# The last 64 rows of h multiplied with all 128 rows of the array

## Chip, cores, metric

One Trainium2 chip, one core. The metric is device microseconds of one execution of the program. Three runs of the kernel before took 818.82, 819.70 and 819.85 us.

## What is computed

The kernel is a cross attention followed by a feed-forward layer in which each row of x goes through one shared expert and one of seven routed ones. B = 16 batches of 100 rows, C = 256, an expert has I = 704 hidden columns. The change touches only the last product of each expert, `... @ w2.T`:

```python
def _swiglu(h, w1, w2, w3):
    return jax.nn.silu(h @ w1.T) * (h @ w3.T) @ w2.T

shared_out = _swiglu(x, sw1, sw2, sw3)
for e in range(n_experts):                 # 7
    y = _swiglu(xf, ew1[e], ew2[e], ew3[e])
    w = jnp.where(sel == e, p, 0.0)        # top 1 of the sigmoid router
    switched = switched + w[:, None] * y
return 0.5 / total_weight * shared_out + switched / total_weight
```

The 704 hidden columns lie on the 128 partitions as IC = 6 blocks: five of 128 and one of IR = 64. The weights of this product are stored with zeros in the rows 704 to 767.

## The kernel before

**Shared stage.** After the attention, x (normalised, transposed) is multiplied with the shared expert in four chunks c of CHB = 4 batches (CHN = 400 columns). TensorE computes gate and up per block m (`shared_up`, L811), ScalarE takes silu (`silu_of`, L1063), VectorE multiplies (`mult_h`, L1352), ScalarE rounds the product to fp32r (`round_h`, L1071, tile h_hi), VectorE subtracts for the remainder (`rest_of_h`, L1358, tile h_lo). `shared_down` (L854) then computes, for each of the chunk's four batches j, 18 matmuls: six blocks m times (h_lo, w_hi), (h_hi, w_lo), (h_hi, w_hi). For m = 5 each reads 64 rows. For j = 0 each block waits for `h_ready`. VectorE adds each batch into x_sb (`shared_acc`, L1481). TensorE starts the down product of a chunk after the up product of the next chunk's first block, so it has work while h is finished. The first blocks of chunk 0 are computed while the last steps of the attention still run; the functions `after(it, u)` on each engine place them, with u counting the steps (PER = 16 in the last round).

**Routing.** After chunk 0's down product, `count_tokens` (L862) counts the rows per expert; VectorE works out places (`pos`) in chunk 1; GpSimd then scatters the 16 batches to DRAM with 16 indirect DMAs (L548), and SyncE loads the sorted rows, 128 to a tile (L420, tile xs).

**Routed stage.** 15 tiles in this data. For tile t TensorE does in this order: transpose xs of tile t + 1 (L879), the up product of t (L904, 18 matmuls), the down product of tile t - 1 (`w_ex`, hT_rt; L915), the transposes of h of t (L923). The down product is in fp32 and runs as 12 matmul instructions, two for each block m; the last two read 64 rows. The expert's up weights are split for each tile: ScalarE rounds both halves (`split_up`, L1130, w_up_hi), VectorE subtracts for the first half and GpSimd for the second (L1577, L563, w_up_lo); their waits are `rw_split` and `rw_split_last`. VectorE also brings the next tile in (`tile_in_T`: meta_in L1568, xsT_hi L1570, xsT_lo L1572), multiplies h (L1613, L1614) and finishes the tile before (`finish`, L1595 to L1598, tile idx); GpSimd adds y_out into the output with an indirect DMA (`add_tile`, L554). From tile 13 on GpSimd waits for each such DMA to land before it goes on.

Before chunk 3, VectorE runs `tile_in_T(0, 0)` and then, behind a register load of tile 0's expert, `split_up(0)`, all ahead of chunk 3's rest_of_h and mult_h; GpSimd runs its own split of tile 0 as soon as the 16 scatters have landed. mult_h(3, 1) is what TensorE's shared_up(3, 3) waits for, since two PSUM banks alternate.

Of the kernel before, what the change touches and what calls it, by code (L numbers as in the profile page):

```python
# [15 lines left out]
B, LQ, C = 16, 100, 256  # L16
# [6 lines left out]
CC = C // 128  # L23
# [25 lines left out]
IC = 6  # L49
IM = (IC - 1) * 128  # L50
IR = I - IM
# [6 lines left out]
W13 = 2 * I  # L58
# [3 lines left out]
CHN = CHB * LQ  # L62
# [33 lines left out]
def build(nc, x, ylay, wq, wkv, wproj, bproj, eye, router, rbias, experts, consts, out):  # L96
    xs_dram = nc.dram_tensor("xs_dram", (NTX * T, XW), F32, kind="Internal").ap()
    with ExitStack() as ctx:
        def sb(name, shape, dt=F32):
            return ctx.enter_context(nc.sbuf_tensor(name, shape, dt))  # L100
# [49 lines left out]
        zeros = sb("zeros", [128, XW])  # L150
# [30 lines left out]
        h_hi = sb("h_hi", [128, IC, CHN], F32R)  # L181
        h_lo = sb("h_lo", [128, IC, CHN], F32R)
# [6 lines left out]
        w_ex = sb("w_ex", [128, E, WROW])  # L189
# [33 lines left out]
        hT_rt = [hT_flat[:, I + IC * T * i:I + IC * T * (i + 1)].rearrange("p (m q) -> p m q", m=IC) for i in range(2)]  # L223


        ps = ctx.enter_context(nc.psum_tensor("ps", [128, 8, 512], F32))
# [54 lines left out]
        def expert_of(eng, t):  # L281
            return eng.value_load(tile_ex[0:1, bass.ds(t, 1)], min_val=0, max_val=E - 1)

        def wait_late(eng, e):

            with eng.If(e > EARLY - 1):
                eng.wait_ge(ld_late, 16 * (E - EARLY))
# [4 lines left out]
        def past(t, n):  # L292

            return not isinstance(t, int) or t > n
# [64 lines left out]
        def gate_bank(c, m):  # L359

            return (6, 0, 2, 0, 2, 6)[m] if static(c) and c == 0 else 2 * (m % 2)
# [224 lines left out]
        def _(pe):  # L586
# [61 lines left out]
            for k in range(CC):  # L648
                for b in range(2):
                    last = pe.transpose(ps_y[:, (2 * k + b) * LQ:(2 * k + b + 1) * LQ], xn[:, b, k * 128:(k + 1) * 128], ident[:LQ, :LQ])  # L650
# [193 lines left out]
            def shared_down(c):  # L844

                for j in range(CHB):
                    if past(c, 0) or j > 1:
                        pe.wait_ge(xacc_ready, c * CHB + j - 1)
                    parts = [(h, w, m) for m in range(IC) for h, w in ((h_lo, w_hi_row), (h_hi, w_lo_row), (h_hi, w_hi_row))]
                    for i, (h, w, m) in enumerate(parts):  # L850
                        rows = 128 if m < IC - 1 else IR
                        if j == 0 and i % 3 == 0:
                            pe.wait_ge(h_ready, c * IC + m + 1)
                        last = pe.matmul(ps[:LQ, 4 + j % 2, 0:C], h[:rows, m, j * LQ:(j + 1) * LQ],  # L854
                                         w[:rows, CC * W13 + m * C:CC * W13 + (m + 1) * C], start=i == 0, stop=i == len(parts) - 1)
                    last.then_inc(down_ready, 1)

            def count_tokens():
# [16 lines left out]
            def transpose_tile(t, par):  # L875

                pe.wait_ge(xs_loaded[par], 8 * (t - par) + 16)
                for k in range(CC):
                    last = pe.transpose(ps[:, 6, k * T:(k + 1) * T], xs[:, par, k * 128:(k + 1) * 128], ident[:])  # L879
                last.then_inc(xsT_in_psum, 1)  # L880
# [10 lines left out]
            def routed(t, par, last=False):  # L891
                if not last:
                    transpose_tile(t + 1, 1 - par)

                    if past(t, 0):
                        pe.wait_ge(rh_ready, t)
                    pe.wait_ge(xsT_ready, t + 1)
                    for lo in range(0, W13, 512):
                        n = min(512, W13 - lo)
                        parts = [(xx, w, k) for xx, w in ((xsT_hi, w_up_lo), (xsT_lo, w_up_hi), (xsT_hi, w_up_hi)) for k in range(CC)]  # L900
                        for i, (xx, w, k) in enumerate(parts):
                            if lo == 0 and i < CC:
                                pe.wait_ge((rw_split, rw_split_last)[k], t + 1)
                            mm = pe.matmul(ps[:, lo // 512, lo % 512:lo % 512 + n], xx[:, par, k, :], w[par][:, k * W13 + lo:k * W13 + lo + n], start=i == 0, stop=i == len(parts) - 1)  # L904
                    mm.then_inc(rgu_in_psum, 1)
                if past(t, 0):

                    e = expert_of(pe, t - 1)
                    wait_late(pe, e)
                    pe.wait_ge(rhT_ready, t)  # L910
                    if past(t, 1):
                        pe.wait_ge(ry_ready, t - 1)
                    for m in range(IC):
                        rows = 128 if m < IC - 1 else IR
                        mm = pe.matmul(ps[:, 5, 0:C], hT_rt[1 - par][:rows, m, :],  # L915
                                       w_ex[:rows, bass.ds(e, 1), CC * W13 + m * C:CC * W13 + (m + 1) * C].rearrange("p o n -> p (o n)"), start=m == 0, stop=m == IC - 1)
                    mm.then_inc(ry_in_psum, 1)
                if not last:

                    pe.wait_ge(rh_ready, t + 1)  # L920
                    for m in range(IC):
                        cols = 128 if m < IC - 1 else IR
                        mm = pe.transpose(ps[:cols, 3 + m // 4, (m % 4) * T:(m % 4 + 1) * T], h_rt[:, m * 128:m * 128 + cols], ident[:])  # L923
                    mm.then_inc(rhT_in_psum, 1)
# [256 lines left out]
        def _(dve):  # L1181
# [153 lines left out]
            def rest_of_shared(i):  # L1335

                dve.wait_ge(wsh_hi_ready, i + 1)
                dve.tensor_tensor(shared_part(w_lo_row, i), shared_part(w_sh, i), shared_part(w_hi_row, i).bitcast(F32), ALU.subtract).then_inc(wsh_ready, 1)
# [6 lines left out]
            def mult_h(c, m):  # L1345

                i = c * IC + m
                rows = 128 if m < IC - 1 else IR
                bank = gate_bank(c, m)
                up = ps[:, bank + 1, 0:CHN] if m < IC - 1 else ps[IR:128, bank, 0:CHN]  # L1350
                dve.wait_ge(silu_ready, i + 1)
                dve.tensor_tensor(h_raw[:rows, m % 2], silu_c[:rows], up, ALU.mult).then_inc(h_raw_ready, 1)  # L1352

            def rest_of_h(c, m):

                rows = 128 if m < IC - 1 else IR
                dve.wait_ge(h_hi_ready, c * IC + m + 1)
                dve.tensor_tensor(h_lo[:rows, m, :], h_raw[:rows, m % 2], h_hi[:rows, m, :].bitcast(F32), ALU.subtract).then_inc(h_ready, 1)  # L1358
# [72 lines left out]
            def normalise_x1(b):  # L1431

                dve.wait_ge(rstd_ready, b + 4)
                dve.wait_ge(xt_ready, b + 3)
                dve.wait_ge(xnT_ready, b + 3)
                normalise(b, 1, x1n_ready)
# [3 lines left out]
            def after(it, u):  # L1440

                if u == PER - 1:
                    normalise_x1(last_b - 1)
                if u == PER:
                    mult_h(0, 0)
                    rest_of_h(0, 0)
                if u == PER + 1:
                    mult_h(0, 1)
                    rest_of_shared(3)
                    rest_of_h(0, 1)  # L1450
                    mult_h(0, 2)
# [122 lines left out]
            def split_up(t, e, par):  # L1574

                dve.wait_ge(rw_hi_ready, CC * t + 1)
                dve.tensor_tensor(w_up_lo[par][:, 0:W13], up_part(e, 0), w_up_hi[par][:, 0:W13].bitcast(F32), ALU.subtract).then_inc(rw_split, 1)  # L1577
# [5 lines left out]
            e = expert_of(dve, 0)  # L1583
# [5 lines left out]
            def finish(t, par):  # L1589
# [7 lines left out]
                dve.wait_ge(idx_ready, t)  # L1597
                dve.scalar_tensor_tensor(idx[:, o:o + 1], meta[:, o, 1:2], -1.0, idx_f[:, o, 0:1], ALU.add, ALU.add).then_inc(ry_ready, 1)  # L1598

            def routed(t, par, last=False):  # L1600
                if last:
                    finish(t, par)
                    return
                tile_in_T(t + 1, 1 - par)
                if not past(t, 0):
                    e = expert_of(dve, 0)
                    with dve.If(e > EARLY - 1):
                        split_up(0, e, 0)
                if past(t, 0):
                    split_up(t + 1, expert_of(dve, t + 1), 1 - par)  # L1610

                dve.wait_ge(rsilu_ready, t + 1)
                dve.tensor_tensor(h_rt[:, 0:IM], silu[:, 0:IM], ps_flat[:, IM:2 * IM], ALU.mult)  # L1613
                dve.tensor_tensor(h_rt[:, IM:I], silu[:, IM:I], ps_flat[:, 2 * IM + IR:W13], ALU.mult).then_inc(rh_ready, 1)  # L1614
                if past(t, 0):
                    finish(t, par)
                else:

                    dve.wait_ge(base_stored, 16 * CHUNKS)
                    split_up(1, expert_of(dve, 1), 1)  # L1620
# [43 lines left out]
```

## Time and profile before

| what | value |
|---|---|
| median of 3 runs | 819.7 us (818.82 to 819.85) |
| profiled execution | 818.86 us, span of the core 817.1 us |
| mean granted TensorE clock | 0.991 of 2.4 GHz |
| TensorE matmul busy | 786.6 us, 96% of the span |
| VectorE, ScalarE, GpSimd busy | 479.0, 419.6, 442.6 us |
| chain that ended last | PE 88%, DVE 3%, issue 2%, ACT 2%, DMA 2%, POOL 2% |
| of that chain, down products | L854 5%, L915 4% |

The profiled execution is 1.76 us longer than its span. The attention ends at about 600 us of the span, the shared stage runs until 683 us, the routed stage until about 806 us; what follows is the last additions into the output. Times in rows are microseconds from the start of the span.

### The profile page before, as it was taken

What the parts mean: (1) busy time and instruction counts of PE and PEld (TensorE: products, weight loads), DVE (VectorE), ACT (ScalarE), POOL (GpSimd) and SP (SyncE); (2) the same over time, 40 slices, a digit from 0 to 9 for tenths busy, and PEclk for the clock granted to TensorE, in tenths of its full rate; (3) what the DMA queues carried; (4) which work ended last, traced back from release to release, by engine and by line L of the source; (5) the groups of instructions that cost most, each with busy time, mean ns of one, the idle gap of its engine ahead of it and who ended that gap; (6) DMA issues with size and microseconds to landing.
All of it is one profiled execution on the core that took longest, in us unless ns stands there. A gap on an engine that the chain in (4) does not pass through costs nothing.

```text
span 817.1 us, 17299 instructions
## 1 busy us (share of the span) xinstructions
PE 786.6 (96%) x6106; PEld 664.4 (81%) x6107; DVE 479.0 (59%) x1028; ACT 419.6 (51%) x1109; POOL 442.6 (54%) x533
## 2 busy tenths in 40 slices
PE   8899999999999999999999999999999997999994
PEld 6778888888888888888888888888889986888873
DVE  3677656656565665656566565567776444455552
ACT  5555555555555555555555555555654333455651
POOL 3566656565565656556565656655500711566663
PEclk9999999999999999999999999999999999999997
DMA  8370000000000000000000000000061314812211
GB/s 288 130 211 19 2 20 2 19 3 15 18 0 18 0 18 2 17 18 0 18 0 18 2 19 1 2 1 2 1 282 68 92 50 180 315 29 32 35 15 18
DMA packets 18800, 40.48 MB, mean 50 GB/s; under 512 B 2396, under 2 KB 14180, under 8 KB 17732
## 3 DMA queue, kind: packets, MB, share of 16 engines
q1 hardware_dynamic: 15428, 36.23, 13.0%
q0 software_dynamic: 3184, 3.30, 2.5%
q10 hardware_dynamic: 144, 0.37, 0.2%
q8 instruction: 27, 0.44, 0.2%
q14 instruction: 17, 0.14, 0.1%
HBM read 32.06 MB, written 8.16 MB: 49 GB/s over the span
## 4 chain that ended last, share of the span: by engine, by line
PE 88%; DVE 3%; issue 2%; ACT 2%; DMA 2%; POOL 2%; DVEq 0%; POOLq 0%; ACTq 0%
PE ps L619 11%; PE ps L751 11%; PE ps L606 10%; PE ps L721 9%; PE ps L697 8%; PE ps L904 7%; PE ps L735 6%; PE ps L591 6%; PE ps L854 5%; PE ps L915 4%; PE ps L625 4%; PE ps L811 4%; PE ps L611 1%; PE ps L923 1%; DMA out<-y_out,idx 1%
## 5 line engine op out<-in xcount | busy, mean ns | idle before, releaser
L515 POOL TENSOR_TENSOR probs<-probs,rinv 100x722 f32<-100x722 f32 x128 | 178.4, 1393 | 197.5 <-DVE rinv L1266 197.4
L1255 DVE TENSOR_REDUCE nmax<-ps 100x2 f32<-100x722 f32 x128 | 116.3, 909 | 116.8 <-PE ps L697 116.5
L999 ACT ACTIVATE probs<-ps,nmax 100x361 f32<-100x361 f32 x256 | 141.5, 559 | 66.2 <-DVE nmax L1255 66.2
L965 ACT ACTIVATE v_sb<-ps 121x512 f32<-121x512 f32 x96 | 57.3, 598 | 163.4 <-PE ps L625 163.4
L751 PE MATMUL ps<-ident,probs 100*121 100x100 f32 x768 | 106.4, 275 | 0.0
L751 PEld LDWEIGHTS ps<-ident,probs 100*121 100x121 f32 x768 | 95.3, 186 | 7.9
L1277 DVE COPY pT<-ps 121x600 f32<-121x600 f32 x128 | 98.3, 768 | 2.5 <-PE ps L751 2.3
L563 POOL TENSOR_TENSOR w_up_lo<-w_ex,w_up_hi 128x1408 fp32r<-128x1408 f32 x16 | 53.5, 3342 | 55.9 <-DMA out<-x_sb 27.1
L721 PEld LDWEIGHTS ps<-pT,v_sb 121*64 121x64 f32 x1536 | 67.6, 137 | 16.6 <-issue 15.9
L721 PE MATMUL ps<-pT,v_sb 121*64 121x100 f32 x1536 | 80.0, 253 | 0.4 <-ACT v_sb L965 0.3
L1266 DVE RECIPROCAL rinv<-rsum 100x2 f32<-100x2 f32 x128 | 21.3, 166 | 98.9 <-ACT probs L999 98.5
L949 ACT ACTIVATE kT_hi<-ps 128x362 fp32r<-128x362 f32 x128 | 60.0, 469 | 33.7 <-PE ps L611 33.7
L1228 DVE TENSOR_TENSOR kT_lo<-ps,kT_hi 128x362 fp32r<-128x362 f32 x128 | 67.0, 524 | 1.0 <-ACT kT_hi L949 1.0
L500 POOL TENSOR_TENSOR q_hi<-q_raw,one 128x100 fp32r<-128x100 f32 x128 | 47.0, 367 | 24.5 <-ACT q_raw L955 18.2
L697 PE MATMUL ps<-kT_hi,q_lo 64*100 64x362 f32 x256 | 55.7, 336 | 1.5 <-ACT probs L999 0.7
L502 POOL TENSOR_TENSOR q_lo<-q_raw,q_hi 128x100 fp32r<-128x100 f32 x128 | 51.0, 398 | 10.0
L591 PE MATMUL ps<-xnT,wq_sb 128*128 (+1 forms) x256 | 54.0, 336 | 1.6 <-ACT xnT L989 1.6
L611 PE MATMUL ps<-yb_ll,w_hi 64*128 64x362 f32 x128 | 54.6, 430 | 0.0
L697 PE MATMUL ps<-kT_lo,q_hi 64*100 64x362 f32 x256 | 52.8, 324 | 0.0
L697 PE MATMUL ps<-kT_hi,q_hi 64*100 64x362 f32 x256 | 52.5, 320 | 0.0
L999 ACT ACTIVATION_READ_ACCUMULATOR probs<-ps,nmax 100x1 f32 x256 | 50.4, 197 | 0.0
L625 PE MATMUL ps<-w_hi,yb_ll 64*121 64x512 f32 x96 | 46.6, 490 | 0.0
(182 smaller groups left out, 1904.7 us busy)
## 6 DMA issues: line engine op xcount, KB each, us to landing
w_ex<-experts SPq DMA_DIRECT2D x7, 2176.0 KB, 13.8
y_raw<-ylay SPq DMA_DIRECT2D x15, 364.0 KB, 3.1
xs_dram<-zeros SPq DMA_DIRECT2D x1, 2838.0 KB, 19.6
w_sh<-experts SPq DMA_DIRECT2D x1, 2176.0 KB, 9.3
xs<-xs_dram SPq DMA_DIRECT2D x16, 129.0 KB, 2.1
out<-x_sb SPq DMA_DIRECT2D x4, 400.0 KB
w_sh<-wkv SPq DMA_DIRECT2D x3, 512.0 KB, 8.2
x_sb<-x SPq DMA_DIRECT2D x3, 400.0 KB
```

Of the source, the lines that this page charges most:

```text
L515: pool.tensor_tensor(probs[:, buf, :, 0:LKV], probs[:, buf, :, 0:LKV], rinv[:, buf, :].unsqueeze(2).broadcast_to([LQ, 2, LKV]), ALU.mult). ...
L591: last = pe.matmul(acc, wq_sb[:, k, cols], xnT[:, k, bass.ds(it * TWO, TWO)], start=k == 0, stop=k == CC - 1)
L606: pe.matmul(acc[:, 0:LKE], w[:, KEY, a, cols], y[:, par, 0:LKE], start=i == 0, stop=False)
L619: pe.matmul(acc[:KT, :], y[:, par, rows], w[:, VALUE, a, cols], start=m == 0, stop=False)
L625: pe.matmul(acc[:KT, :], yb_ll[half_of_rows, par, rows], w_hi[half_of_rows, VALUE, 1, cols], start=False, stop=True).then_inc(v_in_psum, 1)
L697: last = pe.matmul(ps_s[:LQ, h, 0:LKE], qq[rows, buf, :], kk[rows, buf, :], start=m == 0, stop=m == 2)
L721: last = pe.matmul(ps_o[64 * h:64 * h + 64, i * LQ:(i + 1) * LQ], v_sb[:, j, cols], pT[:, i, j, h, :], start=j == 0, stop=j == NKT - 1)
L751: last = pe.transpose(ps_t[:KT, h, j * LQ:(j + 1) * LQ], probs[:, 1 - buf, h, j * KT:(j + 1) * KT], ident[:LQ, :LQ])
L999: last = act.activation(probs[:, buf, h, 0:LKV], ps_s[:LQ, h, 0:LKV], ACT.Exp, bias=nmax[:, buf, h:h + 1], scale=1.0, accum_out=rsum[:, bu ...
L1228: dve.tensor_tensor(kT_lo[:, g % 2, :], acc[:, 0:LKE], kT_hi[:, g % 2, :].bitcast(F32), ALU.subtract).then_inc(kq_lo_ready, 1)
L1255: dve.tensor_reduce(nmax[:, buf, :], ps_s[:LQ, :, 0:LKV], AX.X, ALU.max, negate=True).then_inc(nmax_ready, 1)
L1277: dve.tensor_copy(pT[:, 1 - buf, :, :, :].rearrange("p j h q -> p h j q"), ps_t[:KT, :, 0:NKT * LQ].rearrange("p h (j q) -> p h j q", j=NK ...
```

## The change

In both down products the slice `[:rows]` is dropped, so the block m = 5 too reads 128 rows of h and of the weights. For that the rows 64 to 127 of that block are set to zero once: in h_hi and h_lo by two copies of 64 x 400 elements from a tile of zeros, in the two buffers hT_rt by two memsets of 64 x 128. What is written to these blocks later still covers rows 0 to 63 alone.

```diff
@@ shared_down
                     for i, (h, w, m) in enumerate(parts):
-                        rows = 128 if m < IC - 1 else IR
                         if j == 0 and i % 3 == 0:
                             pe.wait_ge(h_ready, c * IC + m + 1)
-                        last = pe.matmul(ps[:LQ, 4 + j % 2, 0:C], h[:rows, m, j * LQ:(j + 1) * LQ],
-                                         w[:rows, CC * W13 + m * C:CC * W13 + (m + 1) * C], start=i == 0, stop=i == len(parts) - 1)
+                        last = pe.matmul(ps[:LQ, 4 + j % 2, 0:C], h[:, m, j * LQ:(j + 1) * LQ],
+                                         w[:, CC * W13 + m * C:CC * W13 + (m + 1) * C], start=i == 0, stop=i == len(parts) - 1)
@@ routed, on TensorE
                     for m in range(IC):
-                        rows = 128 if m < IC - 1 else IR
-                        mm = pe.matmul(ps[:, 5, 0:C], hT_rt[1 - par][:rows, m, :],
-                                       w_ex[:rows, bass.ds(e, 1), CC * W13 + m * C:CC * W13 + (m + 1) * C].rearrange("p o n -> p (o n)"), start=m == 0, stop=m == IC - 1)
+                        mm = pe.matmul(ps[:, 5, 0:C], hT_rt[1 - par][:, m, :],
+                                       w_ex[:, bass.ds(e, 1), CC * W13 + m * C:CC * W13 + (m + 1) * C].rearrange("p o n -> p (o n)"), start=m == 0, stop=m == IC - 1)
@@ after(it, u) on VectorE
                 if u == PER:
+                    for h in (h_hi, h_lo):
+                        dve.tensor_copy(h[IR:128, IC - 1, :].rearrange("p (a q) -> p a q", a=2), zeros[IR:128, 0:CHN // 2].unsqueeze(1).broadcast_to([128 - IR, 2, CHN // 2]))
                     mult_h(0, 0)
                     rest_of_h(0, 0)
@@ on VectorE, ahead of the routed tiles
+            for i in range(2):
+                dve.memset(hT_rt[i][IR:128, IC - 1, :], 0.0)
```

The number and order of TensorE's instructions stay the same. VectorE gets four more. At the end of the attention (the last copy of transposed probabilities, then the first product of h), VectorE's rows before are:

```order
L1338 TENSOR_TENSOR w_lo<-w_sh,w_hi 128x2x640 [waits wsh_hi_ready]
L1277 COPY pT<-ps 121x2x3x100 [waits pT_in_psum]
L1352 TENSOR_TENSOR hT<-hT,ps 128x400 [waits silu_ready]
L1358 TENSOR_TENSOR h_lo<-hT,h_hi 128x400 [waits h_hi_ready]
L1281 TENSOR_TENSOR o_lo<-ps,o_hi 128x200 [waits o_hi_ready]
```

and now (line numbers of the changed kernel are lower by two here):

```order
L1336 TENSOR_TENSOR w_lo<-w_sh,w_hi 128x2x640 [waits wsh_hi_ready]
L1275 COPY pT<-ps 121x2x3x100 [waits pT_in_psum]
L1444 CAST h_hi<-zeros 64x400
L1444 CAST h_lo<-zeros 64x400
L1350 TENSOR_TENSOR hT<-hT,ps 128x400 [waits silu_ready]
L1356 TENSOR_TENSOR h_lo<-hT,h_hi 128x400 [waits h_hi_ready]
L1279 TENSOR_TENSOR o_lo<-ps,o_hi 128x200 [waits o_hi_ready]
```

The two copies stand between the copy of the last probabilities and mult_h(0, 0). Between the shared and the routed stage VectorE had, after the last four additions into x_sb:

```order
L1481 SCALAR_TENSOR_TENSOR x_sb<-ps,small,x_sb 100x256 [waits down_ready] x4
L279 TENSOR_LOAD tiles_used [waits tiles_known]
L279 ISA x2
L1568 COPY meta_in<-xs 128x2 [waits xsT_in_psum]
L1570 CAST xsT_hi<-ps 128x256
```

and now:

```order
L1481 SCALAR_TENSOR_TENSOR x_sb<-ps,small,x_sb 100x256 [waits down_ready] x4
L1601 MEMSET hT 64x128 x2
L279 TENSOR_LOAD tiles_used [waits tiles_known]
L279 ISA x2
L1568 COPY meta_in<-xs 128x2 [waits xsT_in_psum]
L1570 CAST xsT_hi<-ps 128x256
```

The two memsets (tile hT, the buffers hT_rt) stand ahead of the load of the number of tiles.

## Rows read from the trace of the kernel before

**Rows 1.** Chain that ended last, 655 to 696 us: start, us, what.

```profile
661.79 0.08 DVE meta_in L1568
...
663.67 1.63 DVE w_up_lo L1577
...
666.32 4.60 PE ps L811 x24
...
674.43 0.58 DVE h_lo L1358
...
683.02 0.63 issue
```

**Rows 2.** Timeline of TensorE, shared down product; brackets: idle before, releaser.

```profile
675.90 0.28 PE L854 MATMUL ps<-w_hi,h_hi 128*100 128x256 f32 x1
...
677.31 0.28 PE L854 MATMUL ps<-w_hi,h_hi 128*100 128x256 f32 x1
677.52 0.36 PE L854 MATMUL ps<-w_hi,h_lo 64*100 64x256 f32 x1
...
678.24 0.28 PE L854 MATMUL ps<-w_lo,h_hi 128*100 128x256 f32 x1
```

**Rows 3.** Timeline of the routed stage, 735 to 746 us, TensorE and GpSimd.

```profile
736.43 2.95 PE L915 MATMUL ps<-w_ex,hT 128*128 x12
...
739.31 0.87 PE L923 MATMUL ps<-ident,hT 128*128 128x128 f32 x6
...
740.02 0.38 PE L879 MATMUL ps<-ident,xs 128*128 128x128 f32 x2
...
744.02 3.33 POOL L563 TENSOR_TENSOR w_up_lo<-w_ex,w_up_hi 128x1408 fp32r<-128x1408 f32 x1 [1.52 <-ACT w_up_hi L1130]
744.08 2.10 PE L915 MATMUL ps<-w_ex,hT 128*128 x9
```

**Rows 4.** Timeline of VectorE and TensorE at the end of the attention.

```profile
590.89 0.56 DVE L1352 TENSOR_TENSOR hT<-hT,ps 128x400 f32<-128x400 f32 x1
...
594.05 0.37 DVE L1281 TENSOR_TENSOR o_lo<-ps,o_hi 128x200 fp32r<-128x200 f32 x1 [1.42 <-ACT o_hi L1016]
...
600.34 0.36 PE L675 MATMUL ps<-ident,hT 100*128 100x100 f32 x2 [0.95 <-DVE hT L1209]
```

**Rows 5.** Timeline of VectorE, shared stage: copies and casts.

```profile
617.71 0.16 DVE L1502 COPY cum<-cum 100x7 f32<-100x7 f32 x1
...
622.35 0.18 DVE L1502 COPY cum<-cum 100x56 f32<-100x56 f32 x1
...
661.77 0.42 DVE L1570 CAST xsT_hi<-ps 128x256 fp32r<-128x256 f32 x1
```

**Rows 6.** Timeline of GpSimd and VectorE around splits of the weights.

```profile
657.80 3.21 POOL L563 TENSOR_TENSOR w_up_lo<-w_ex,w_up_hi 128x1408 fp32r<-128x1408 f32 x1 [3.35 <-issue]
...
688.10 3.16 POOL L563 TENSOR_TENSOR w_up_lo<-w_ex,w_up_hi 128x1408 fp32r<-128x1408 f32 x1 [27.10 <-DMA out<-x_sb]
...
689.78 2.97 DVE L1577 TENSOR_TENSOR w_up_lo<-w_ex,w_up_hi 128x1408 fp32r<-128x1408 f32 x1
```

**Rows 7.** Line L1202: ns min/median/max, first and last start us, forms.

```profile
L1202 DVE TENSOR_SCALAR rstd<-mv x3: 170/170/404, 7.0 to 74.6; 100x2 f32<-100x2 f32 x2, 100x12 f32<-100x12 f32 x1
```

**Rows 8.** Timeline of the DMA queue of SyncE.

```profile
656.22 0.84 SPq L420 DMA_DIRECT2D xs<-xs_dram  x2
```

**Rows 9.** Chain that ended last, from 690 us: the last tiles.

```profile
785.82 0.17 DVE idx L1598
...
791.40 3.17 POOL w_up_lo L563
...
801.98 1.23 DVE idx L1598
...
809.25 1.56 POOL out L554
```

**Rows 10.** Busy time by engine in one stretch; then granted clock, DMA.

```profile
692.70:696.00 3.30, 3.11 (x7) 2.51 (x8) 2.50 (x5) 1.57 (x2) 1.54 (x1) 0.50 1.01 433
```

## The prediction

> **What bounds the kernel now.** I first read the chain that ended last: TensorE holds 88% of it, so a matmul that starts earlier moves the end unless something else is late. Then its pieces where the change acts. In chunk 3 the chain leaves TensorE: it goes over VectorE's meta_in, the split of tile 0's weights (663.67) and mult_h, until TensorE resumes at 666.32; it leaves again for h_lo of the last block (674.43), and between the stages it is 0.63 of waiting for the last addition into x_sb [rows 1]. In the last two tiles it leaves TensorE for good: an addition DMA, a GpSimd split, another DMA, and so on to the last L554 at 809.25 [rows 9]. Then the timeline of TensorE inside a down product, for what a 64-row block costs.
>
> **The 64-row blocks in the shared down product.** Twelve steps between matmuls of 128 rows, from 675.90 to 677.31, take 1.41 us, 0.118 each. The next five, from 677.31 to 678.24, lead into the three 64-row matmuls and out again to the second 128-row one; they take 0.93, not 0.59: 0.34 more [rows 2]. The delay stands on entering (0.21 instead of 0.12), on the matmul after it, and the same on leaving. The 64 rows save nothing, as 0.118 apart is also the pace among themselves. There are 16 such blocks. In chunks 0 to 2 all 12 lie on the path: 4.0 us (a little under 12 x 0.34, since the last of a chunk leads into other work). In chunk 3 entering the first is hidden behind the wait for h_lo (674.43 to 675.0), leaving the last behind the wait for the addition [rows 1]: two whole and two halves, 1.0 us.
>
> **In the routed tiles.** Nine 128-row instructions, 744.08 with 2.10 busy, step by (2.10 - 0.38) / 8 = 0.215, 0.38 being the duration of one. The twelve of a whole down product would then take 2.58 to the next instruction; the transposes start 739.31 - 736.43 = 2.88 later. These step by (0.87 - 0.27) / 5 = 0.12 where the two of xs step by 0.38 - 0.27 = 0.11, so they lose 0.05 more in total [rows 3]. Together 0.35 a tile, of which 0.2 before the down product's end and 0.15 behind it.
>
> The Trainium skill (TensorEngine Tiling (Array Packing), Key Properties) says that changing the tiling mode, not only the tile, drains the engine. By that rule the whole excess goes when all rows are used, and a drain that another cause makes would stay. The rows agree with it: the excess is there on entering and on leaving, and it is alike for 3 and for 2 matmuls inside.
>
> **How much of it the routed stage keeps.** The period is 744.08 - 736.43 = 7.65. GpSimd's split, on which the second matmul of the next up product waits, ends at 747.35; the xs transposes come at 740.02 + 7.65 = 747.67 and that matmul some 0.45 later. So 0.7 us of slack stand against 0.35, and the split's own chain starts from the transposes' end and moves with them [rows 3]. Kept. But at the end only what is gained up to idx at 785.82 counts: from there DMA landings and GpSimd's splits follow one another to 809.25; even idx at 801.98 takes 1.23, until the split ends [rows 9]. 785.82 lies behind the 12th of 15 down products: 11 x 0.35 + 0.2 = 4.0 us. The memsets fall where VectorE waits for TensorE (the 0.63 of issue and the xs transposes [rows 1]); without that cover they would cost some 0.3, but tile 0's h comes 5 us later, so nothing.
>
> **The two copies.** They stand ahead of mult_h(0, 0) at 590.89. It starts right behind the copy of pT, while its silu was ready before. ScalarE's rounding, one more rounding, silu and o_hi follow it; VectorE waits 1.42 for that o_hi, and from 594.05 works without a pause up to the statistics of the last batch, which end in L1209 and in TensorE's wait of 0.95 for it at 600.34 [rows 4]. I see no slack on this way, so the copies cost their full length. No row shows this operation. From below: copies within SBUF of 7 and of 56 elements take 0.16 and 0.18, so 0.4 ns an element and 0.32 for 400. From above: a cast of 256 from PSUM takes 0.42; with its rise over the 0.16 of the small copy, 1 ns an element, 0.57 [rows 5]. Two of them: 0.64 to 1.1. A gain is excluded, as VectorE is not free there. Source and destination lie in SBUF, as in the first rows, and neighbours overlap a little, so I take 0.6.
>
> **What is late next: VectorE before chunk 3.** TensorE reaches chunk 3 by 4.0 - 0.6 = 3.4 us earlier. The sorted rows do not: their scatter starts from the counts behind chunk 0, so only 1.3 - 0.6 = 0.7 earlier. xs was ordered at 656.22 [rows 8] and lands about 2 us later, so at 657.6 now, and TensorE comes at 657.8: no wait. But GpSimd's split, 657.80 to 661.01, hangs on the same scatter and moves to 657.1 to 660.3. Before, VectorE's meta_in (661.79 in the chain) came just after its end; now it would be due at 658.3, in the middle. Does GpSimd's instruction hold it? Rows: L1577 with its start at 689.78 takes 2.97 and not 1.63, ending 1.5 behind GpSimd's end at 691.26 [rows 1, 6]; and a tensor_scalar of only two elements took 404 ns once, where its median is 170 [rows 7]. If it is held, meta_in ends at 660.3, the split of tile 0 follows 1.8 later (661.86 to 663.67, [rows 1]), at 662.1 and not 663.7: 1.6 us earlier, not 3.4. TensorE's 666.32 follows the split, and 1.8 us are given back as a longer wait of TensorE in chunk 3 (about 2.3 us).
>
> The Trainium skill (SBUF — State Buffer, SBUF: two separate sides) says that the port pair of VectorE and GpSimd is an exclusive lock, taken by a VectorE copy in a two-port mode or with two SBUF inputs; it names fp32 copies within SBUF as such. By it meta_in is held and the time is the one I forecast; this speaks against a part of the change's gain. Without a hold on meta_in the split alone would come at 660.3, just free.
>
> **Sum.** +0.6 (copies) - 4.0 (chunks 0 to 2) + 1.8 (held meta_in) - 1.0 (chunk 3) - 4.0 (routed) = -6.6 us. Against the profiled 818.86 that is 812.3; the median of the runs is 0.8 above it, so 813.1, and I say 813.0.
>
> **Rivals.**
> 1. meta_in is not held. Two elements may pass, as most small operations do. Then -8.4: 811.3. For: one row of 404 ns is thin. Against: it is the same kind.
> 2. Only half of the excess goes, because the second delayed matmul has another cause. Gains halve to 2.0, 0.5 and 2.0; TensorE comes to chunk 3 by 1.4 earlier, GpSimd's split by 0.05, meta_in loses 0.7; -3.2: 816.5.
> 3. The change does nothing to the gaps: they belong to the block, not to its rows. Then only the copies are left, +0.6 to +1.1: 820.5, within what a measurement can tell. Against: blocks of the same product with 128 rows have no such gap [rows 2].
> 4. Slower. From 692.70 to 696.00 the clock was granted at 0.50, after pauses of TensorE in tile 0; seven rows of work there took twice their time, up to 1.7 us for such a stretch [rows 10]. A longer pause in chunk 3 (2.3 us) can bring one more. It decides only from 5 extra falls on (8.2 us: the gain and 1.6), and I see one or two places. If it did, 821.5 or more.
>
> **Numbers.** What a measurement of this kernel can tell from no change is 0.2%, 1.6 us. Chances: forecast 0.62, rival 1 0.19, rival 2 0.08, rival 3 0.07, rival 4 0.02, more gain than rival 1 0.02. Faster 0.91, same 0.07, slower 0.02. Range: 811.3 less the spread of the runs (about 0.5) gives 810.8; at the top the forecast with copies at 1.1, one fall of the clock now and then, and the spread: 815.3. The likeliest alone is 812 to 814.5.
>
> **What would show it.** In the changed profile: L854 in steps of 0.118 through m = 5; a period of 7.3 in the routed tiles; CASTs of 0.36 and TensorE's 600.34 at about 600.9; meta_in in chunk 3 ending with GpSimd's split and lasting over 1 us, L1577 behind it at about 662.1, TensorE's wait there 2.3; the last L554 6.6 us earlier. Wrong I would be if the sorted rows land later than TensorE comes, if copies move more than their length, or if a wait for rw_split_last appears in the tiles.

## The result and the profile after

The changed kernel takes 814.1 us (median of 4 runs, 812.91 to 815.95) where the kernel before, run beside it, takes 819.6 (818.82 to 819.85): a ratio of 0.9932 [0.9919, 0.9945], 5.5 us faster. Forecast were 813.0 and 6.6 us. The profiled execution is the slowest of the four, 815.95 us with a span of 814.2 and a mean granted clock of 0.985, where before it was 0.991. So I first ask what the clock did, then what the program did.

The profile's page gives the engines' busy time, and the chain that ended last:

```profile
PE 780.5 (96%) x6106; PEld 669.9 (82%) x6107; DVE 482.5 (59%) x1032; ACT 419.6 (52%) x1109; POOL 442.8 (54%) x533
...
PE 88%; DVE 3%; issue 2%; ACT 2%; POOL 2%; DMA 1%; DVEq 0%; POOLq 0%; ACTq 0%
```

TensorE is 6.1 us less busy, and holds the same share of the chain. The windows over four stretches (us, then busy time and instructions of PE, PEld, DVE, ACT, POOL, then granted clock, DMA share, GB/s) show the clock:

```profile
35.90:39.10 3.20, 3.16 (x14) 3.08 (x15) 1.69 (x4) 1.19 (x4) 0.98 (x1) 0.50 0.95 321
56.40:59.60 3.20, 3.20 (x14) 3.09 (x14) 0.84 (x3) 1.51 (x5) 1.75 (x2) 0.50 0.07 22
667.30:670.60 3.30, 3.30 (x12) 3.27 (x11) 1.31 (x3) 1.35 (x3) 0.00 (x0) 0.50 0.00 0
691.20:697.90 6.70, 4.78 (x11) 3.79 (x12) 4.23 (x5) 3.21 (x4) 3.60 (x2) 0.50 0.99 418
```

TensorE runs there at 1.2 instead of 2.4 GHz. Before, apart from the program's end, there were two such stretches, each 3.4 us: at 37.3 and at 692.7 [rows 10]. Now there are four and the last is twice as long (6.8 instead of 3.4). The one at 56.3 lies in the attention, far ahead of anything that was changed; the one at 667.3 comes behind TensorE's pause in chunk 3.

The shared down product, twelve steps as in [rows 2] and then the block m = 5, TensorE's timeline (start, duration):

```profile
679.12 0.28 PE L853 MATMUL ps<-w_hi,h_lo 128*100 128x256 f32 x1
...
680.54 0.28 PE L853 MATMUL ps<-w_hi,h_lo 128*100 128x256 f32 x1
...
681.02 0.28 PE L853 MATMUL ps<-w_lo,h_hi 128*100 128x256 f32 x1
```

Twelve steps take 1.42, 0.118 each. The matmul at 680.54 is the first of m = 5, the one at 681.02 the second of the next batch: 0.48 for these four steps, where before they took 0.72 (677.52 to 678.24 in [rows 2]). From the first to the last matmul of a chunk's down product it is 8.40 us instead of 9.56. In the routed tiles the timeline answers to [rows 3]:

```profile
735.76 2.75 PE L913 MATMUL ps<-w_ex,hT 128*128 x12
738.35 0.82 PE L921 MATMUL ps<-ident,hT 128*128 128x128 f32 x6
739.00 0.38 PE L878 MATMUL ps<-ident,xs 128*128 128x128 f32 x2
...
743.00 3.33 POOL L563 TENSOR_TENSOR w_up_lo<-w_ex,w_up_hi 128x1408 fp32r<-128x1408 f32 x1 [1.37 <-ACT w_up_hi L1128]
743.07 2.75 PE L913 MATMUL ps<-w_ex,hT 128*128 x12
```

The whole down product takes 738.35 - 735.76 = 2.59 to the transposes, not 2.88, and the period is 743.07 - 735.76 = 7.31 instead of 7.65. GpSimd's split still ends ahead of its reader, with no new wait.

Now the two places where something was added. VectorE at the end of the attention, against [rows 4]; ahead of those rows the kernel before had

```profile
590.19 0.78 DVE L1277 COPY pT<-ps 121x600 f32<-121x600 f32 x1 [0.23 <-PE ps L751]
```

and the changed one has

```profile
591.31 0.78 DVE L1275 COPY pT<-ps 121x600 f32<-121x600 f32 x1 [0.21 <-PE ps L751]
592.13 0.37 DVE L1444 CAST h_hi<-zeros 64x400 fp32r<-64x400 f32 x1
592.41 0.36 DVE L1444 CAST h_lo<-zeros 64x400 fp32r<-64x400 f32 x1
592.79 0.57 DVE L1350 TENSOR_TENSOR hT<-hT,ps 128x400 f32<-128x400 f32 x1
...
595.95 0.37 DVE L1279 TENSOR_TENSOR o_lo<-ps,o_hi 128x200 fp32r<-128x200 f32 x1 [1.42 <-ACT o_hi L1014]
```

The copies last 0.37 and 0.36, and the product behind them starts 1.48 behind the copy of pT, where it was 0.70. VectorE's wait for o_hi is 1.42 as before, so it soaks up nothing. TensorE's transposes come 602.25 - 591.31 = 10.94 behind pT, instead of 600.34 - 590.19 = 10.15: 0.79 later. The timelines of VectorE, GpSimd and TensorE before chunk 3, against [rows 1, 6]:

```profile
659.82 1.77 DVE L1568 COPY meta_in<-xs 128x2 f32<-128x2 f32 x1
...
658.34 3.22 POOL L563 TENSOR_TENSOR w_up_lo<-w_ex,w_up_hi 128x1408 fp32r<-128x1408 f32 x1 [3.34 <-issue]
...
665.86 0.64 PE L811 MATMUL ps<-x_hi,w_lo 128*128 128x400 f32 x2 [1.91 <-DVE hT L1350]
```

meta_in copies two elements a partition and takes 1.77, until GpSimd's split ends at 661.56. VectorE's own split follows at 663.21 and the product that TensorE waits for behind it. TensorE has 2.26 between two starts where it had 0.69; as idle time in the profile's rows that is 1.91 and 0.34. Last, the chain at the end, against [rows 9]:

```profile
782.97 0.17 DVE idx L1598
...
799.03 1.45 DVE idx L1598
801.26 3.69 DMA out<-y_out,idx
806.42 1.56 POOL out L554
```

The last L554 is at 806.42, 2.83 earlier, and idx of tile 11 at 782.97, 2.85 earlier than 785.82: the end follows the 12th down product step for step, as forecast.

Laid piece after piece, the two traces add up (us, after minus before):

| piece | forecast | measured |
|---|---|---|
| attention, up to the last pT copy | 0 | +1.12 (the stretch at 56.3) |
| pT to the second transposes: two copies | +0.6 | +0.79 |
| first down product to xs transposes (12 blocks, 54.72 to 50.85) | -4.0 | -3.87 |
| xs transposes to TensorE's return (5.12 to 6.64) | +1.8 | +1.52 |
| return to down product of chunk 3 (5.51 to 7.11) | 0 | +1.60 (the stretch at 667.3) |
| chunk 3's down product (11.82 to 10.86) | -1.0 | -0.96 |
| to idx of the 12th down product (102.17 to 99.14) | -4.0 | -3.03 (with +0.7 for the longer stretch at 691.2) |
| idx to the end of the span | 0 | -0.05 |
| sum | -6.6 | -2.88 |

The +0.7 is read against the kernel with 96 rows below, whose stretch in tile 0 is short, as before, and whose piece is 98.41. The three clock entries are 3.4 us; without them the sum is some -6.3. In this execution the program's part is nearly as forecast, and more than half of its gain is missing by the clock. The median of the four runs has lost less, 1.1 of 6.6.

### The profile page after: what moved, and what is told of

Same layout as the page of the kernel before. It is cut to its first block, busy times and chain, and to the rows that moved or that the text cites. A ratio compares the mean times of both kernels' runs of the same rounds, so it can differ in the third digit from the quotient of the medians.

```text
span 814.2 us, 17303 instructions
## 1 busy us (share of the span) xinstructions
PE 780.5 (96%) x6106; PEld 669.9 (82%) x6107; DVE 482.5 (59%) x1032; ACT 419.6 (52%) x1109; POOL 442.8 (54%) x533
## 4 chain that ended last, share of the span: by engine, by line
PE 88%; DVE 3%; issue 2%; ACT 2%; POOL 2%; DMA 1%; DVEq 0%; POOLq 0%; ACTq 0%
PE ps L619 11%; PE ps L751 11%; PE ps L606 10%; PE ps L721 9%; PE ps L697 8%; PE ps L903 7%; PE ps L735 6%; PE ps L591 6%; PE ps L625 4%; PE ps L811 4%; PE ps L913 4%; PE ps L853 4%; PE ps L611 1%; DMA out<-y_out,idx 1%; PE ps L921 1%
```

## Experiments

Ratios stand against the kernel before, run in turn with each; brackets are 95% intervals. Four questions were open: is it really GpSimd's split that holds meta_in; do the parts add up; is the gap a matter of 64 rows or of the change between shapes; and how much does the clock take.

**GpSimd's split of tile 0 later** (on the changed kernel)

```diff
@@ GpSimd, ahead of its split_up(0)
+            pool.wait_ge(h_ready, CHUNKS * IC)
```

> The changed kernel with one wait more: GpSimd splits tile 0's second half of the weights only when all of h of the shared stage is done (h_ready at 24), so at about 675 us instead of 658 us. Theory (GpSimd's instruction holds VectorE's meta_in, and TensorE's long pause in chunk 3 follows from it, with falls of the clock behind it): meta_in takes 0.16 and not 1.77 us, TensorE resumes in chunk 3 some 1.7 us earlier, the pause there is under 1 us, and no stretch of clock 0.5 follows it: 811.5 to 812.5 us against 814.1 of the changed kernel. Rival (meta_in waits for something else, such as the landing of xs): meta_in still takes over 1 us and the time stays at 814.1.

Measured: 811.3 us (810.78 to 811.38, 4 runs), 0.9898 [0.9883, 0.9913]. Timelines of VectorE, TensorE and GpSimd, and the window of chunk 3's pause, in this kernel:

```profile
658.47 0.17 DVE L1569 COPY meta_in<-xs 128x2 f32<-128x2 f32 x1
660.91 1.62 DVE L1578 TENSOR_TENSOR w_up_lo<-w_ex,w_up_hi 128x1408 fp32r<-128x1408 f32 x1 [1.49 <-issue]
...
663.56 0.63 PE L812 MATMUL ps<-x_hi,w_lo 128*128 128x400 f32 x2 [0.78 <-DVE hT L1351]
...
673.07 3.23 POOL L563 TENSOR_TENSOR w_up_lo<-w_ex,w_up_hi 128x1408 fp32r<-128x1408 f32 x1 [19.59 <-DVE h_lo L1357]
...
656.00:672.00 16.00, 14.21 (x87) 13.30 (x85) 9.01 (x17) 5.52 (x11) 0.00 (x0) 1.00 0.18 50
```

The same copy, with GpSimd's split out of its way, takes 0.17; TensorE's wait is 0.78, not 1.91, and the clock stays at 1.00. What holds the copy is GpSimd's instruction. The Trainium skill (SBUF — State Buffer, SBUF: two separate sides) speaks of an exclusive lock between VectorE's fp32 copies and GpSimd; the two durations 1.77 and 0.17 agree. Repeated beside the changed kernel itself:

> The changed kernel once more, on the same chip as the two that follow, since its four runs spread over 3 us. Theory (a pause of about 2 us in chunk 3 brings a stretch of half clock in some executions and not in others): again some 813 to 816, with mean granted clocks from 0.991 down to 0.985, the slower runs at the lower clocks. Rival (it is steady): all within 1 us.

> The late split once more. Theory: 811.3, spread under 1.5 us, about 2.5 under the changed kernel, of which 1.7 is the held copy and the rest the clock. Rival (the first four runs were lucky): within 1.7 of the changed kernel.

The changed kernel took 813.92 (812.09 to 815.5, 5 runs), 0.9929 [0.9915, 0.9943]; its profile again has meta_in at 1.76, the pause (between starts) at 2.09 and half clock 1.3 behind TensorE's return, at 666.8. The late split took 812.3 (810.89 to 812.91, 5 runs), 0.9915 [0.9901, 0.9928], with meta_in at 0.16, a pause of 0.70 and the clock at 1.00. The advantage is 1.6 us here and was 2.8 above; I had put it near 2.5.

**The late split on the kernel before** (same line)

> The kernel before with GpSimd's split of tile 0 put behind the last h_ready, and nothing else. Theory: there meta_in comes after that split anyway, so nothing is held and nothing is gained: 819.6 us, and the pause in chunk 3 stays at 0.69. Rival (the late split is good by itself, whatever the change): about 817, as much faster as the late split was than the changed kernel.

Measured: 818.89 (818.26 to 820.29, 11 runs) against 818.82, ratio 1.0 [0.9991, 1.0009].

```profile
661.36 0.16 DVE L1569 COPY meta_in<-xs 128x2 f32<-128x2 f32 x1
```

There meta_in was free anyhow. So the hold is no old cost that the late split uncovers: the change made it, by bringing TensorE and VectorE 2.5 us forward against GpSimd's split, which hangs on the scatter (the xs transposes from 661.20 to 659.22, the split from 657.80 to 658.34).

**One half of the change at a time.** First the shared product alone (routed product as before, no memsets):

```diff
@@ routed, on TensorE
+                        rows = 128 if m < IC - 1 else IR
...
+                        mm = pe.matmul(ps[:, 5, 0:C], hT_rt[1 - par][:rows, m, :],
```

> Only the shared down product reads 128 rows, with the two zero copies; the routed one reads 64 as before. Theory: copies +0.8, chunks 0 to 2 -4.0, held meta_in +1.7, chunk 3 -1.0, so -2.5: 817.1 us against 819.6. Rival (nothing is given back in chunk 3): -4.2, 815.4. Rival (the gaps in the shared product stay): 820.4.

Measured: 817.85 (815.99 to 819.76, 10 runs), 0.998 [0.997, 0.9989]; the expected 817.1 lies within the runs, 0.7 below their median. The one run at a mean clock of 0.991 took 815.99, where the kernel before took 818.28 to 818.59 at that clock: 2.3 to 2.6 less, forecast 2.5. Chunks of 8.40 and a period of 7.638: the halves don't touch. meta_in took 1.68 and the pause was 2.00, yet the window over them reads

```profile
658.00:670.00 12.00, 10.35 (x58) 9.99 (x59) 8.67 (x13) 3.98 (x8) 2.01 (x1) 1.00 0.18 50
```

with the clock at 1.00: a pause of about this length isn't always followed by half clock. Then the routed product alone:

```diff
@@ shared_down
+                        rows = 128 if m < IC - 1 else IR
...
+                        last = pe.matmul(ps[:LQ, 4 + j % 2, 0:C], h[:rows, m, j * LQ:(j + 1) * LQ],
@@ after(it, u) on VectorE
-                    for h in (h_hi, h_lo):
-                        dve.tensor_copy(h[IR:128, IC - 1, :]...)
```

> Only the routed down product reads 128 rows, with the two memsets; the shared one reads 64 as before. Theory: the period of a tile falls from 7.64 to 7.30 and all up to idx of the 12th down product counts: -4.0, 815.6 us. meta_in in chunk 3 comes after GpSimd's split and takes 0.16. Rival (GpSimd's chain of the last tiles starts from something fixed): less than -3. Rival (all 15 tiles count): -5.1, 814.5.

Measured: 814.86 (814.2 to 816.4, 5 runs), 0.9945 [0.9931, 0.9958], just above the second rival's 814.5. The two runs at a mean clock of 0.991 took 814.2 and 814.44, against 818.3 to 818.6 for the kernel before at 0.991: 4.1 us, as the theory has it. The period is 7.307, and meta_in, behind GpSimd's split, takes 0.16. At equal clock the halves add up to 6.4 to 6.7, the forecast's sum. So nearly two thirds of the gain sit in the routed stage, where no engine gives any of it back; of the shared stage's 4.8 the copies (0.8) and the held meta_in (1.5) eat about half, and the clock takes its part in both.

**The zeros alone** (kernel before with copies and memsets, products as before)

```diff
@@ after(it, u) on VectorE
+                    for h in (h_hi, h_lo):
+                        dve.tensor_copy(h[IR:128, IC - 1, :]..., zeros...)
@@ ahead of the routed tiles
+            for i in range(2):
+                dve.memset(hT_rt[i][IR:128, IC - 1, :], 0.0)
```

> The two zero copies and the two memsets alone, with 64-row matmuls in both down products as before. Theory: mult_h(0, 0) starts 0.8 us later against the copy of pT, and all behind it with it: 820.4 us against 819.6; the memsets are hidden. Rival (the copies have slack): 819.6.

Measured: 820.39 (820.19 to 821.43, 11 runs) against 818.82 (27 runs), 1.0019 [1.001, 1.0028]: 1.6 us, twice what the copies explain. The trace shows the 0.79 again, in the same shape:

```profile
591.69 0.37 DVE L1446 CAST h_hi<-zeros 64x400 fp32r<-64x400 f32 x1
591.98 0.36 DVE L1446 CAST h_lo<-zeros 64x400 fp32r<-64x400 f32 x1
592.35 0.57 DVE L1352 TENSOR_TENSOR hT<-hT,ps 128x400 f32<-128x400 f32 x1
```

The other 0.8 goes with the clock: all runs of this kernel are at 0.987 to 0.989, while 11 of the 27 before are at 0.991. In the profiled execution it lies ahead of the copies. The copy of pT before them starts at 590.88, 0.7 later than 590.19, although up to there the two programs are the same. The window over the first half clock of this execution:

```profile
35.40:42.10 6.70, 6.41 (x25) 5.61 (x27) 3.43 (x10) 1.20 (x4) 2.81 (x4) 0.50 1.00 327
```

The stretch of half clock in the attention is 6.8 long here and 3.4 before. The zeros come too late in the program to have done that by their own work; why all 11 runs are below 0.991 stays open.

**The zeros on GpSimd, with the late split**

```diff
@@ GpSimd, behind mult_h(0, 0); TensorE and SyncE wait for h_zeroed
+            for i in range(4):
+                h, q = (h_hi, h_lo)[i // 2], i % 2 * (CHN // 2)
+                pool.tensor_tensor(h[IR:128, IC - 1, q:q + CHN // 2], zeros[IR:128, 0:CHN // 2], one[IR:128]..., ALU.mult).then_inc(h_zeroed, 1)
@@ after(it, u) on VectorE
-                    for h in (h_hi, h_lo):
-                        dve.tensor_copy(h[IR:128, IC - 1, :]...)
```

> As the late split, and the zeros of h_hi and h_lo are written by GpSimd (four instructions of 64 x 200, behind mult_h(0, 0), where GpSimd is idle) in place of VectorE's two copies. TensorE waits for them ahead of its first 128-row block m = 5, SyncE ahead of the loads of the first experts. Theory (VectorE's copies lie on the path with their full length): TensorE's L675 at the end of the attention comes 0.78 us earlier against the rest of the timeline, and the time is 0.8 under that of the late split, 810.8 to 811.8 us. Rival (there was slack, the copies cost nothing): the same time as the late split. Rival (GpSimd's writes hold h_lo(0, 0) or L1209): the same or slower.

> The late split with GpSimd's zeros once more. Theory: the 0.79 us that its trace shows between the last copy of pT and the last batch's transposes is there in the time too: 810.5, 0.8 under the late split. Rival (it is lost again behind it or in the clock): the same as the late split, 811.3.

Measured: 811.63 (810.79 to 812.37, 4 runs), 0.9907 [0.9892, 0.9922], then 811.15 (810.65 to 812.98, 5 runs), 0.9903 [0.9889, 0.9917]. The second one's timeline of VectorE, then TensorE:

```profile
591.07 0.78 DVE L1286 COPY pT<-ps 121x600 f32<-121x600 f32 x1 [0.21 <-PE ps L760]
591.77 0.56 DVE L1361 TENSOR_TENSOR hT<-hT,ps 128x400 f32<-128x400 f32 x1
...
601.22 0.36 PE L684 MATMUL ps<-ident,hT 100*128 100x100 f32 x2 [0.95 <-DVE hT L1218]
```

The product starts 0.70 behind pT again and the transposes come 601.22 - 591.07 = 10.15 behind it, to the hundredth as before the change, with TensorE's wait back at 0.95. So VectorE had no slack there. In time the step isn't shown: over both sets (9 runs each) the late split has a median of 811.38, with GpSimd's zeros 811.15, and the runs spread by over 2. Both beat the changed kernel and the kernel before.

**96 rows in the last block** (zeros as in the changed kernel)

```diff
@@ both down products
+                        rows = 128 if m < IC - 1 else 96
...
+                        ... h[:rows, m, ...], w[:rows, ...]
```

> The changed kernel with block 5 read with 96 rows in both down products (32 of them zero). Theory (the array changes its form for 64 rows and not for 96): no gaps, down products of chunk 0 in 8.40 us from first to last matmul, period 7.31, 814.1 us. Rival (any number of rows under 128 delays): 9.56 and 7.64, about 820.4.

Measured: 813.92 (811.79 to 815.6, 4 runs), 0.9945 [0.9927, 0.9963]. TensorE's timeline in the block m = 5:

```profile
610.47 0.28 PE L854 MATMUL ps<-w_hi,h_hi 128*100 128x256 f32 x1
610.59 0.29 PE L854 MATMUL ps<-w_hi,h_lo 96*100 96x256 f32 x1
610.71 0.28 PE L854 MATMUL ps<-w_lo,h_hi 96*100 96x256 f32 x1
...
610.95 0.28 PE L854 MATMUL ps<-w_hi,h_lo 128*100 128x256 f32 x1
```

Steps of 0.12 between 128 and 96 rows and back: no gap, so it isn't every change of the number of rows that costs; of the two tried, only 64 does. The weight loads (PEld) show what goes with the gap; first the kernel before on entering m = 5, then this kernel:

```profile
658.21 0.16 PEld L854 LDWEIGHTS ps<-w_hi,h_lo 64*100 64x100 f32 x1 [0.16 <-issue]
658.22 0.36 PE L854 MATMUL ps<-w_hi,h_lo 64*100 64x256 f32 x1
...
610.47 0.16 PEld L854 LDWEIGHTS ps<-w_hi,h_lo 96*100 96x100 f32 x1
```

With 96 rows the load starts at 610.47, 0.12 ahead of its matmul at 610.59, under the matmul before it. With 64 rows load and matmul start together (658.21, 658.22), and on leaving again (658.74 both): at the switch the load isn't hidden. Whether that is all of it no run here tells. The second long step needs no switch: in the kernel before it also stands behind a wait, with 128 rows on both sides (673.28 to 673.48). It goes away together with the first.

This trace is also the changed kernel's program, but for the rows, with a better clock: meta_in held (1.64), a pause of 1.98 and

```profile
656.00:672.00 16.00, 14.03 (x86) 13.11 (x84) 10.03 (x16) 5.23 (x11) 3.22 (x1) 1.00 0.18 50
```

no fall behind it; in tile 0 half clock lasts 3.4, as before. Its span is 810.0, 7.1 below the one before, 0.57 of it from ahead of the copies: 6.5 for the change, where the forecast's sum is 6.6.

**Two neighbouring blocks with 64 rows** (m = 4 and 5; rows 64 to 127 of block 4 are left out of the sum)

```diff
@@ both down products
+                        rows = 128 if m < IC - 2 else IR
...
+                        ... h[:rows, m, ...], w[:rows, ...]
```

> The kernel before with blocks 4 and 5 of both down products read with 64 rows; the rows 64 to 127 of block 4 are left out of the result. Theory (the delay belongs to changing between 128 and 64 rows): one entry and one exit for each product as before, the four delayed matmuls are at the start of block 4 and behind block 5, none between the two blocks: 819.6 us. Rival (the delay belongs to each 64-row block): 0.34 more for each of 16 and some 12 products that count, 829 us.

TensorE's timeline from the last 128-row matmul through the six of 64 rows:

```profile
609.49 0.28 PE L854 MATMUL ps<-w_hi,h_hi 128*100 128x256 f32 x1
609.70 0.36 PE L854 MATMUL ps<-w_hi,h_lo 64*100 64x256 f32 x1
609.90 0.27 PE L854 MATMUL ps<-w_lo,h_hi 64*100 64x256 f32 x1
610.02 0.28 PE L854 MATMUL ps<-w_hi,h_hi 64*100 64x256 f32 x1
610.14 0.28 PE L854 MATMUL ps<-w_hi,h_lo 64*100 64x256 f32 x1
...
610.38 0.28 PE L854 MATMUL ps<-w_hi,h_hi 64*100 64x256 f32 x1
610.58 0.36 PE L854 MATMUL ps<-w_hi,h_lo 128*100 128x256 f32 x1
```

0.21 on entering, 0.20 behind it, then 0.12 also from block 4 to block 5 (610.02 to 610.14), and 0.20 on leaving. A chunk takes 9.58 and the period is 7.638, as with one block: the cost is one entry and one exit, whatever lies inside. But the time is 822.3 (818.5 to 824.81, 10 runs), 1.0045 [1.003, 1.0061], where 819.6 was expected by this theory and 829 by its rival. Its runs order themselves by their mean clock, from 818.5 at 0.991 to 824.8 at 0.982. At equal clock they are those of the kernel before: 818.5 against 817.96 to 818.82 at 0.991, 820.14 against 819.65 to 820.61 at 0.987. The profiled one has a stretch of 6.8 in tile 0 instead of 3.4, and one more in the last tile:

```profile
691.70:698.30 6.60, 5.95 (x15) 4.82 (x16) 2.96 (x5) 1.92 (x2) 4.29 (x1) 0.50 1.00 419
804.40:807.60 3.20, 3.20 (x8) 2.27 (x8) 0.00 (x0) 0.00 (x0) 1.55 (x1) 0.50 0.25 22
```

Trace and time at equal clock bear out the theory of the gap; the median doesn't, and why the clock falls more often in this kernel is open.

## Why the prediction came out as it did

- **The 64-row blocks**: the step held, in the shared and in the routed product. No gap is left in m = 5; 3.87 and 0.96 us came in the shared stage where 4.0 and 1.0 were forecast. Rivals 2 and 3 fall: the whole excess went, and 96 rows or a second 64-row block show that it belongs to the switch from and to 64 rows. The Trainium skill (TensorEngine Tiling (Array Packing), Key Properties) ties the drain to a change of tiling mode; the 0.20 on each side and the 0.12 inside agree.
- **The routed tiles**: the period fell by 0.335, forecast 0.35, with no new wait for the split. Up to the 12th idx 3.76 us came in the kernel with 96 rows, where tile 0's clock is as before, and 3.03 in the changed kernel; forecast 4.0: mis-sized by some 0.2, most of it 11 tiles by the 0.015 that each is short.
- **The tail**: only what is gained up to idx of the 12th down product counts. Held: 2.85 there, 2.83 at the last L554.
- **The two copies**: mechanism right, size low. I took 0.6 for both, below even my own lower bound of 0.64; they last 0.37 and 0.36 and move all behind them by 0.79.
- **meta_in**: the step held, and rival 1 (not held, 811.3) falls by the 1.77. The size was high: +1.5, not +1.8. One of its two supports was misread: the tensor_scalar of 404 ns in [rows 7] is the one of 12 elements (74.63 us, 100x12), not of two. It ends at 75.03, and GpSimd's instruction of 74.04 lasts 0.97, to 75.01, so it spoke for the hold all the same.
- **The program's sum**: -6.3 in the changed kernel's trace and -6.5 in that with 96 rows, against -6.6. Part of this closeness is luck. The held meta_in was put too high by 0.3; the cost of the copies was put too low, and the gains of chunks 0 to 2 and of the routed tiles too high, by 0.1 to 0.2 each. These errors cancel in part.
- **The clock**: this step of the prediction failed. Its sum compared a changed execution with one before at the same clock, and put a fall only into rival 4, as something that needs five of them to decide and has a chance of 0.02, and as "now and then" in the upper end of the range. Two places of half clock are new. One is behind the pause in chunk 3, where rival 4 had the place and the price right (measured 1.60 for one stretch, up to 1.7 forecast): of the four profiles with a pause of 1.98 to 2.26 between starts the two of the changed kernel have it, those of the shared half alone and of 96 rows don't, and none of the nine with an idle time under 0.8 there has it. The other is tile 0, where the stretch is 6.8 long, and not 3.4, in seven of the eight profiles of kernels whose routed product reads 128 or 96 rows, and in one of the five others; against the eighth it costs 0.3 to 1.0. The gain between the medians is 1.1 short of the forecast. Terms of this size would fill that; how much of it each has in the runs without a profile isn't shown. At a mean clock of 0.991 the changed kernel took 812.09 (one run of nine), that with 96 rows 811.79, and the kernel before 817.96 to 818.82.

## To carry to other kernels

A block of fewer rows at the end of a contraction can cost more than the rows it saves: compare the step into it, inside it and out of it with the pace around it, and fill it with zeros if the step is longer. Then follow what comes earlier to the other engine that doesn't: here 1.5 us, and in some executions 1.6 more by the clock, were given back at one VectorE copy that slid under a GpSimd split, and moving the split behind the work that needed VectorE won back 1.6 to 2.8 us. Where a change lengthens a pause of TensorE, put a stretch of half clock behind it into the sum, with a chance.

## What the chip showed that I had not expected

- A copy of two fp32 elements a partition within SBUF is held until GpSimd's instruction ends: it takes 1.64 to 1.77 us instead of 0.16, in each of the four traces in which the two overlap.
- 96 rows keep the pace of 128 (0.12), 64 rows cost 0.34 us for each block of them in the fp32r product, and neighbouring 64-row blocks share it. At the switch the weight load isn't hidden under the matmul before.
- The clock moves the time in places that no edit touches. The last copy of pT in the attention starts at 589.4 to 590.2 us in the eight profiles with one stretch of 3.4 at half clock before it, and at 590.9 to 591.3 in the five with two such stretches or one of 6.8, the changed kernel's two among them.
- Runs of one kernel differ by 3 us, with two blocks of 64 rows by 6, and they go with the mean granted clock: for the changed kernel 812.91 and 813.72 at 0.989, 814.49 at 0.987, 815.95 at 0.985. A difference of less than a microsecond, as that of the zeros on GpSimd, is seen in the trace before it is seen in the time.
